# Projection stage: order of the context, zero, key and weight transfers changed

**Trace summary.** How to read it: one execution, slowest core, us unless ns; L and a number is a source line. 1 busy time by engine, 2 the same in 40 slices (tenths; PEclk the granted TensorE clock), 3 DMA queues, 4 the chain that set the end, 5 groups by cost and what they waited for, 6 DMA issues and landing times. The chain is left out here.

```text
span 3902.8 us, 46028 instructions
## 1 busy us (share of the span) xinstructions
PE 3611.3 (93%) x17868; PEld 2318.5 (59%) x17868; DVE 2529.3 (65%) x3462; ACT 1920.9 (49%) x1962; POOL 1776.0 (46%) x744
## 2 busy tenths in 40 slices
PE   6999899989999999986797999999999887799997
PEld 5777688755555555432674455555554375588886
DVE  2222234347777777637796877777776464699997
ACT  2111211145555555642683456555656321577785
POOL 1111111149999999920000599999998320100000
PEclk8999999999999999996897799999999998799999
DMA  6455655553333333102686233333331101799996
GB/s 254 162 185 186 204 174 174 180 154 87 87 74 85 87 87 82 51 23 106 263 356 215 56 85 87 87 85 81 88 87 30 49 1 48 276 370 373 376 380 252
DMA packets 215944, 593.83 MB, mean 152 GB/s; under 512 B 42624, under 2 KB 108192, under 8 KB 161840
## 3 DMA queue, kind: packets, MB, share of 16 engines
q1 hardware_dynamic: 176944, 517.47, 40.8%
q10 hardware_dynamic: 36864, 67.13, 4.6%
q0 software_dynamic: 1920, 6.29, 0.5%
HBM read 470.64 MB, written 120.09 MB: 151 GB/s over the span
## 5 line engine op out<-in xcount | busy, mean ns | idle before, releaser
L636 DVE TENSOR_REDUCE maxima<-psum 128x1 f32<-128x512 f32 x2048 | 1290.4, 682 | 387.7 <-PE psum L631 384.1
L745 ACT ACTIVATE pt<-psum 128x1024 f32<-128x1024 f32 x1024 | 1019.3, 1025 | 702.9 <-PE psum L656 697.7
L759 POOL TENSOR_TENSOR exp_sums<-pt 128x1024 f32<-128x1024 f32 x342 | 818.6, 2394 | 266.0 <-PE psum L672 132.8
L631 PE MATMUL psum<-ks,first_q 96*128 96x512 f32 x2048 | 814.5, 447 | 19.7 <-DMA first_q<-q_parts 8.4
L762 POOL TENSOR_TENSOR exp_sums<-exp_sums,pt 128x1024 f32<-128x1024 f32 x310 | 737.3, 2378 | 45.8 <-ACT pt L745 1.5
L668 PE MATMUL psum<-pt,vs 128*32 128x512 f32 x4096 | 675.5, 599 | 4.6 <-DVE head_rows L772 2.2
L631 PEld LDWEIGHTS psum<-ks,first_q 96*128 96x128 f32 x2048 | 394.0, 192 | 477.7 <-DVE maxima L636 321.2
L672 PE MATMUL psum<-exp_sums,constants 128*32 128x512 f32 x1408 | 671.3, 599 | 0.0
L656 PE MATMUL psum<-qs,ks 97*128 97x512 f32 x2048 | 649.8, 400 | 15.1 <-ACT pt L745 15.1
L1422 DVE TENSOR_TENSOR moe_cut<-moe_raw,moe_cut 128x2048 fp32r<-128x2048 f32 x244 | 557.1, 2291 | 57.7 <-ACT moe_cut L1364 52.7
L1364 ACT CAST moe_cut<-moe_raw 128x2048 fp32r<-128x2048 f32 x244 | 467.2, 1921 | 64.9 <-PE psum L97 64.9
(11 more groups left out here) (310 smaller groups left out, 4395.9 us busy)
## 6 DMA issues: line engine op xcount, KB each, us to landing
moe_raw<-in_moe_w SPq DMA_DIRECT2D x244, 1024.0 KB, 7.8
ks<-k_parts SPq DMA_DIRECT2D x384, 256.0 KB, 4.6
k_parts<-kparts ACTq DMA_DIRECT2D x256, 256.0 KB, 2.9
cx<-in_ctx SPq DMA_DIRECT2D x32, 1024.0 KB
v_heads<-vrow SPq DMA_DIRECT2D x32, 1024.0 KB, 5.8
vs<-v_heads SPq DMA_DIRECT2D x32, 1024.0 KB, 5.3
first_q<-q_parts SPq DMA_DIRECT2D x96, 64.0 KB, 4.0
qs<-q_parts SPq DMA_DIRECT2D x96, 64.0 KB, 4.9
```

The source lines that it names most:

```text
L631: pe.matmul(self.c.bank[self.FIRST_BANK + k % 3], self.first_q[s][:, t * P:(t + 1) * P], self.ks[s][part][0:3 * DH, at:at + CHUNK], start= ...
L636: dve.tensor_reduce(self.maxima[:, h % 2, i % TT, i // TT:i // TT + 1], self.c.bank[self.FIRST_BANK + k % 3], X, ALU.max).then_inc(*self.f ...
L745: act.activation(self.pt[:, self.slot(h, b) + i:self.slot(h, b) + i + 2, :], self.c.psum[:, at:at + 2, :], ACT.Exp).then_inc(*self.exp.up())
L759: engine.tensor_tensor(to, self.pt[:, slot:slot + R, :], self.pt[:, slot + R:slot + 2 * R, :], ALU.add).then_inc(*signal.up())
```

**Starting point.**

| what | before |
|---|---|
| median of three runs | 3908.72 us |
| profiled execution, its own time | 3904.15 us |
| its span in the trace | 3902.8 us |
| TensorE busy in the span | 3611.3 us (93%) |
| TensorE idle before L95, 0 to 720 us, ended by GpSimd's low part (L335) | 39.7 us in 9 waits |
| the same, ended by VectorE's value rows (L329) | 16.1 us in 6 waits |
| SyncE issues the zero stores (L176, L178) | 21.55 to 43.5 us |
| SyncE issues the first keys (L526) and values (L530) | 437.05 to 445.6 us |

**Reference program.**

```python
x = x + xattn(layernorm(x), ctx, ctx, WQ0, bQ0, WK0, bK0, WV0, bV0, WO0, bO0)   # x [512,512], ctx [8192,512], 16 heads
...                                                                             # attn, ffn
x = x + xattn(layernorm(x), ctx, ctx, in_proj_weight, in_proj_bias, out_w, out_b)
...
# inside xattn: kp = ctx @ w_k.T + b_k ; vp = ctx @ w_v.T + b_v   (8192 x 512 each)
```

**Modification.** Four things are changed. Chunk 1 is loaded behind the first weights and biases, before layer 1's weights, the constants, `x` and the query weights; the load itself still waits until GpSimd has made chunk 0's low part. The stores of zeros (15 + 4 transfers of 256 KB) are issued in chunk 2, behind the load of chunk 3. Head 0's four key parts, which were all issued in chunk 16 with head 1's first part and head 0's values, are issued one each in chunks 17 to 20, and the other two in chunk 21. VectorE's split of layer 1's key weights, in chunk 15, comes behind the first of the four value rows and no longer ahead of them.

```diff
-    LOAD_QUERIES, LOAD_KEYS, SEND_ROW = 6, NCHUNK, 28
+    STORE_ZEROS, LOAD_QUERIES, LOAD_KEYS, SEND_ROW = 2, 6, NCHUNK + 1, 28
...
                     sp.dma_start(self.bv[:, layer], A["bv"][layer].partition_broadcast(P)).then_inc(*self.bias_in.up())
+                load_chunk(1)
         sp.dma_start(self.const[:], A["constants"]).then_inc(*self.x_in.up())
         sp.dma_start(self.x[:], A["x"].rearrange("(t p) d -> p t d", p=P)).then_inc(*self.x_in.up())
         a.load_query_weights(sp)
-        sp.wait_ge(*self.zeroed.at(1))
-        for t in range(TILES1):
-            sp.dma_start(S["x_slots"][t * P:(t + 1) * P, :], self.nothing[:]).then_inc(*self.zeros_out.up())
-        for t in range(TT):
-            sp.dma_start(S["y_slots"][(EXPERTS + t) * P:(EXPERTS + t + 1) * P, :], self.nothing[:]).then_inc(*self.zeros_out.up())
         for m in range(self.CHUNKS):
             l, n = divmod(m, NCHUNK)
-            if m + 1 < self.CHUNKS:
+            if m and m + 1 < self.CHUNKS:
                 load_chunk(m + 1)
+            if m == self.STORE_ZEROS:
+                sp.wait_ge(*self.zeroed.at(1))
+                for t in range(TILES1):
+                    sp.dma_start(S["x_slots"][t * P:(t + 1) * P, :], self.nothing[:]).then_inc(*self.zeros_out.up())
+                for t in range(TT):
+                    sp.dma_start(S["y_slots"][(EXPERTS + t) * P:(EXPERTS + t + 1) * P, :], self.nothing[:]).then_inc(*self.zeros_out.up())
...
                 sp.wait_ge(*self.v_out.at(NCHUNK))
-                a.load_first_keys(sp)
+            if 0 <= m - self.LOAD_KEYS < a.PARTS:
+                a.load_k(sp, 0, m - self.LOAD_KEYS)
+            if m == self.LOAD_KEYS + a.PARTS:
+                a.load_k(sp, 1, 0)
+                a.load_v(sp, 0)
...
-            if m + 1 == NCHUNK:
-                split_weights(2)
             if m:
                 dve.wait_ge(*self.v_out.at(m))
             for t in range(CHUNK // P):
+                if m + 1 == NCHUNK and t == 1:
+                    split_weights(2)
                 dve.wait_ge(*self.v_made.at(m * KD + t + 1))
```

**After the run.** About level: a run takes 0.39% less time than it did.

The changed kernel takes 3892.57 us (median of 14 runs, 3886.66 to 3895.66) against 3908.28 us for the kernel before (14 runs): ratio 0.9961, 95% interval 0.9953 to 0.9970, a gain of 15.7 us. The profiled execution took 3890.58 us with a span of 3889.3 us, 13.5 us under the span before.

What follows compares the result with a forecast made beforehand. TensorE was taken to bound the projection stage, with later stages starting behind it. The terms 19 + 1.5 + 8 + 2.8 - 4 gave 27 us, from 3908.7 to about 3881 us, range 3866 to 3895.

Steps and rivals of the forecast that it cites:

- the class that got 0.15: Whole kernel: measured time within 0.5% of the kernel before, chance 0.15.
- A gap closed in the projection shortens the kernel by its length: Projection stage: TensorE is busy there outside a few gaps and later stages start behind it, so closed gaps count fully.
- Loading chunk 1 early: Gap between chunks 0 and 1: chunk 1 starts at 42 to 43 us, saving about 19 us plus 1.5 us of low-clock matmuls.
- less traffic ahead of the key stores: Chunk 0: with less traffic there, its last key eviction, which ScalarE's cast of chunk 1 awaits, comes at about 35 us.
- Splitting the key weights behind the first value row: Layer 1's weight split, chunk 15: moving it frees VectorE for the value rows and removes a 2.8 us wait.
- Zero stores in chunk 2: Chunks 2 and 3: zero stores fill the DMA engines, load the key stores and delay chunk 3's split, minus 4 us.
- Keys a quarter a chunk: Key loads from chunk 16 on: spreading the burst saves 8 of the 10 us loss put on it.
- A quarter of the keys a chunk should leave 2 of it: Spread key loads: of the 10 us loss put on chunk 16's burst, 2 us remain.

**Why the prediction was right in its direction and range, and wrong in some of its steps.**

Forecast were 3881 us (3866 to 3895), and with a chance of 0.82 a gain over 0.5%. Measured were 3892.57 us, a gain of 15.7 us or 0.39%: inside the range, but only because the range was 29 us wide: the gain was 11.6 us short of the 27 us forecast, and it fell in the class that got 0.15. The main cause of the gain is that chunk 1 was loaded early: TensorE's wait for it fell from 16.69 to 1.07 us, and this one move alone gave 3894.0 us, 13.6 us under the kernel before beside it (3907.6). The main cause of the shortfall is the place of the spread key loads: in the traces the spread lost 3.4 us where it should have saved 8, and with the same loads issued later in each chunk the kernel took 3879.2 us. Term by term:

- *A gap closed in the projection shortens the kernel by its length.* It held as well as the traces can show it. The changed kernel was 13.4 us ahead when the values of chunk 30 were stored, and its span was 13.5 us shorter; in the traces of four variants of the change the span gained 0.9 to 5.8 us less than the projection.
- *Loading chunk 1 early: 19 us and 1.5 us of lower clock.* Right in kind, 2 us too large: 18.3 us at the end of chunk 1, and the granted clock behind the gap rose from 0.71 to 1.00. Chunk 1 was ready at 44.75 us and not at 42 to 43, because the step "less traffic ahead of the key stores" failed. With the zero stores gone, the chunk, both of layer 1's weights, the constants, `x` and the query weights moved through the same 20 us at 398 GB/s (379 before), and ScalarE waited 8.09 us for the first key store to land (6.87 before). Done alone, this one move gave 3894.0 us, ratio 0.9957 (0.9943 to 0.9971), not to be told from the whole change.
- *Splitting the key weights behind the first value row: 2.8 us.* Right: 2.6 us more ahead at the end of chunk 15, and the wait of 2.8 us has gone.
- *Zero stores in chunk 2: minus 4 us.* Right in size: 4.7 us lost in the chunks 2 and 3. What they cost at the start was misread: TensorE's wait of 2.5 us for chunk 0's value rows was put down to them, and it stands unchanged, 2.5 us, in the changed kernel, where they come later. With only chunk 1's load moved and the zero stores left in front, 6.0 us were lost in chunk 2, because its load came late behind them, and 1.6 us of that came back by chunk 14. So their move as such brought 1 us at most.
- *Keys a quarter a chunk: 8 of 10 us saved.* This is the step that failed. "A quarter of the keys a chunk should leave 2 of it" took the cost to be proportional to the burst, and 2 us for all five chunks. Chunk 16 did give 9.1 us, but the chunks 17 to 21 lost 12.5 us: 2.6, 0.9, 1.4, 1.3 and 6.3. Net minus 3.4 us in place of plus 8: 11.4 us, most of the 14 us by which the 13.4 us gained in the trace fall short of the 27 us forecast.

The mechanism behind the failed step was shown by two runs. With the keys put back into one burst and all else as changed, the kernel took 3888.5 us, the chunks 17 to 21 took 120.3 us instead of 132.7, and chunk 16 took 32.1 us instead of 23.7. With the key loads in the same chunks, but issued behind the first value row, it took 3879.2 us (ratio 0.9922, 0.9906 to 0.9939) and the five chunks took 120.5 us. So neither the bytes nor the chunks set the loss, but the moment: issued at the start of a chunk, right behind the next context chunk, the loads run against the chunk's first two key stores. There are two eviction buffers, and each is taken until its stores land. In chunk 21 the stores of the first two key products took 10.3 us instead of 5.7, ScalarE stood 10.81 us before the third key product instead of 4.9 (in the chunks from 20 on, waits of up to 5.6 us cost nothing), the value rows behind it came late, and TensorE waited and then ran at a clock of 0.77. I had read the burst of chunk 16 as too many bytes at once; the trace of before already held the better reading, since TensorE was released there by the value rows, which stand on VectorE behind a key eviction that waits for such a store. In chunk 16 of the kernel before, ScalarE's third and fourth evictions:

```profile
445.45 0.69 ACT L276 ACTIVATE kparts<-psum,bk 128x512 fp32r<-128x512 f32 x1 [8.70 <-DMA k_parts<-kparts]
...
452.45 0.69 ACT L276 ACTIVATE kparts<-psum,bk 128x512 fp32r<-128x512 f32 x1 [6.31 <-DMA k_parts<-kparts]
```

The burst had one virtue that the sum left out: it was issued once, 6 us behind the store of chunk 15's values, and hit one chunk's key stores. The quarters hit five.

**What to carry to other kernels.**

Before a prefetch is spread out, find the short transfer whose landing frees a buffer, and see at what moment of each step it travels; place the prefetch in the part of the step in which none is under way. Spreading a load over several steps at the wrong moment multiplies the collisions. When several moves are made at once, a time stamp that every step leaves in both traces (here the store of the values) shows in one table what each was worth.

**What the runs showed of the hardware.**

Stores on ScalarE's queue are not shielded from loads on SyncE's: over a chunk, 256 KB took 3.2 us (median) without and 5.9 us with 1.75 MB of loads more; the four stores that met the loads took 10.3 us instead of 5.7. For 4 us of that time their queue moved 3 packets and SyncE's 438; over the next 6 us they moved 215 and 231. The price of a like load is far from constant: a 768 KB key part issued at the start of a chunk cost between 0.9 and 4.1 us, and 1 MB of values issued alone there cost 0.3 us in its chunk. The price followed ScalarE's wait for a free buffer: 6.55 us cost 0.3, 8.39 cost 3.7 and 10.81 cost 6.3 us. And a disturbance is not only its wait: in chunk 21 the two waits of TensorE that the trace names sum to 4.1 us (2.6 and 1.5), while the chunk was 6.3 us longer; part of the rest stands in the stretches behind, at granted clocks of 0.77 (560 to 565 us) and 0.89 (565 to 570 us) where an undisturbed chunk has 1.00.
